# Attention block in float32: one of GpSimd's ten chunk additions per group moved to VectorE, with new instruction orders

## The edit

VectorE computes `probs[8] + probs[9]`, the first addition of the second half, into `chunk_sum` ("Q" in REDUCE_STEPS), where GpSimd did it before. GpSimd's addition of chunk 10, which continues the same tile, waits for the new semaphore `dve_added`; so does ScalarE before it overwrites the ring slots of chunks 8 and 9. The last group is as before. The orders of all four engines are new: the same numbers of s, u, w, t and T, in other places.

```diff
-STEPS = ("ssususu", "suussusuwuu", "ssuussu", "suwusususu",
-         "suwuussusuwuuu", "sssuwusuu", "sssuuwusuu", "ssusutusu",
-         "ssususu", "susususwww", "susussuu", "swwsuuss",
-         "suusuwusuus", "sususwwwsT", "ssuusws", "suuusstsu")
+STEPS = ("uususussu", "suwusususu", "suwusussu", "susususu",
+         "suwusussuu", "suwusussuu", "ssususu", "sutusussuu",
+         "swsusuusw", "ssuususwwww", "ssuususww", "susuussu",
+         "suswsuuus", "ssuwusus", "susuuwwTsus", "suusutuss")
...
-ADD_ORDER = ((14, 1), (1, 0), (2, 0), (15, 1), (3, 0), (4, 0), (5, 0), (6, 0), (9, 0), (10, 0), (7, 0), (11, 0),
-             (12, 0), (13, 0))
+ADD_ORDER = ((14, 1), (1, 0), (15, 1), (2, 0), (3, 0), (4, 0), (5, 0), (6, 0), (10, 0), (7, 0), (11, 0), (12, 0), (13, 0))
+
+ON_DVE = 9
...
 REDUCE_STEPS = ("rrrrrrrrrrrrrrrrrrrrrrrrrrrrrrr"
-                "rrrrrrrrrrSIrrDrrrrrrrrrrrrrOrNL"
-                "rrrrrr")
-
-
-EXP_STEPS = ("eeeeeeeeeeeeeeeeeeeekeeeeeeeeeee"
-                "eeeeeeeeeeeeeeeeoeeeeeeeeeeneeee"
+                "rrrrSrrrIrrrQrrrrrrrrDrrrrrrrrrN"
+                "OLrrrrr")
+
+
+EXP_STEPS = ("eeeeeeeeeeeeeeeeeeeeeeeeeeeekeee"
+                "eeeeeeeeeeeeeeeeeeeeeeoeeeeeneee"
                 "eee")
...
-        ADDS = sum(end - start - JOINS for start, end in zip(SUM_STARTS, SUM_ENDS))
+        ADDS = sum(end - start - JOINS for start, end in zip(SUM_STARTS, SUM_ENDS)) - 1
...
+            elif c in (ON_DVE - 1, ON_DVE):
+                eng.wait_ge(dve_added, g + 1)
...
+            def add_pair(g):
+
+                n = g * SUMS + sum_of(ON_DVE)
+                wait(dve, den_done, n - 1)
+                dve.wait_ge(exp_done, HG * (g * KC + ON_DVE + 1))
+                nc.vector.tensor_tensor(chunk_sum[:, n % 2, :], probs[:, (ON_DVE - 1) % PRING, :],
+                                        probs[:, ON_DVE % PRING, :], ALU.add).then_inc(dve_added, 1)
...
+                    elif what == "Q":
+                        add_pair(g)
```

More of the change, by code:

```diff
@@ L231, in build @@
         added = sem("added")
+        dve_added = sem("dve_added")
         joined = [sem(f"joined{b}") for b in range(2)]
```

## The computation

```python
def attn(x, w_attn, w_out):                      # x: (1, 2048, 512), 16 query heads of 32, one k and one v head
    q, k, v = jnp.split(x @ w_attn.T, [512, 544], axis=2)
    ...                                          # q, k rotated by cos, sin of the position
    scores = jnp.einsum('bhqd,bkd->bhqk', q, k) * 32 ** (-0.5)
    attn = softmax(scores, axis=-1)
    out = jnp.einsum('bhqk,bkd->bhqd', attn, v).transpose(0, 2, 1, 3).reshape(B, T, 512)
    return out @ w_out.T

x = x + layernorm(attn(layernorm(x), w_attn, w_out))
x = x + layernorm(layernorm(x) @ (weight * scale[:, None]).T + bias)
```

## Where the time went without the edit

| what | value |
| --- | --- |
| median of 3 runs | 1045.16 us (1044.6 to 1045.23) |
| the profiled execution | 1045.52 us, span 1043.7 us |
| TensorE (PE) busy | 1006.9 us, 96% |
| VectorE (DVE) busy | 863.4 us, 83% |
| ScalarE (ACT) busy | 662.8 us, 64% |
| GpSimd (POOL) busy | 825.6 us, 79% |
| chain that ended last | PE 69%, POOL 11%, DVE 8%, issue 8%, DMA 2% |
| max transposes ("T", L966) | 16, started from 123.0 to 880.8 us |

### Profiler output for the unedited kernel

How to read it: one execution, slowest core, us unless ns; L and a number is a source line. 1 busy time by engine, 2 the same in 40 slices (tenths; PEclk the granted TensorE clock), 3 DMA queues, 4 the chain that set the end, 5 groups by cost and what they waited for, 6 DMA issues and landing times.

```text
span 1043.7 us, 15547 instructions
## 1 busy us (share of the span) xinstructions
PE 1006.9 (96%) x5360; PEld 563.6 (54%) x5360; DVE 863.4 (83%) x1505; ACT 662.8 (64%) x1257; POOL 825.6 (79%) x283
## 2 busy tenths in 40 slices
PE   5999999999999999999999999999999999999994
PEld 4995454555454455555555455454545454347883
DVE  5999996979797978888888888887879798777774
ACT  4551176676766676766676666676667666855653
POOL 1342089999999999999999999999999999323442
PEclk9996599999999999999999999999999999999998
DMA  4240004455545554545354545454545454256621
GB/s 149 62 141 0 17 16 98 96 107 101 107 98 107 99 105 89 112 82 112 81 117 86 119 89 118 86 117 81 112 82 112 82 122 82 41 142 181 181 90 51
DMA packets 44967, 101.01 MB, mean 97 GB/s; under 512 B 5984, under 2 KB 23008, under 8 KB 37344
## 3 DMA queue, kind: packets, MB, share of 16 engines
q0 software_dynamic: 8496, 61.87, 29.7%
q1 hardware_dynamic: 36400, 38.23, 13.2%
HBM read 12.78 MB, written 4.19 MB: 16 GB/s over the span
## 4 chain that ended last, share of the span: by engine, by line
PE 69%; POOL 11%; DVE 8%; issue 8%; DMA 2%; ACT 1%; SPq 0%; POOLq 0%; ACTq 0%; DVEq 0%
PE ps L919 19%; PE ps L978 19%; PE o_ps L987 17%; PE ps L880 9%; POOL chunk_sum L483 9%; DVE max_part L685 3%; DVE chunk_sum L826 3%; PE den_ps L995 2%; DVE max_part L690 1%; PE ps L870 1%; DMA chunk_sum<-probs 1%; POOL chunk_sum L481 1%; POOL o_t L507 1%; DMA x_in<-x 1%; PE o_ps L870 1%
## 5 line engine op out<-in xcount | busy, mean ns | idle before, releaser
L690 DVE TENSOR_REDUCE max_part<-ps 128x1 f32<-128x512 f32 x960 | 595.8, 682 | 78.6 <-PE ps L919 78.3
L604 ACT ACTIVATE probs<-ps 128x512 f32<-128x512 f32 x960 | 506.4, 603 | 235.7 <-PE ps L978 229.4
L483 POOL TENSOR_TENSOR chunk_sum<-chunk_sum,probs 128x2048 f32<-128x2048 f32 x121 | 566.2, 4680 | 7.2
L978 PE MATMUL ps<-q_op,k_op 98*128 98x512 f32 x1024 | 370.4, 414 | 2.0 <-ACT probs L604 1.0
L919 PE MATMUL ps<-k_op,q_op 96*128 96x512 f32 x960 | 364.1, 418 | 0.9
L978 PEld LDWEIGHTS ps<-q_op,k_op 98*128 98x128 f32 x1024 | 190.1, 189 | 144.7 <-ACT probs L604 58.8
L919 PEld LDWEIGHTS ps<-k_op,q_op 96*128 96x128 f32 x960 | 178.8, 190 | 148.3 <-DVE max_part L690 105.9
L987 PE MATMUL o_ps<-probs,v_sb 128*32 128x512 f32 x2048 | 256.7, 601 | 0.0
L483 POOL TENSOR_TENSOR chunk_sum<-probs 128x2048 f32<-128x2048 f32 x30 | 141.8, 4727 | 40.4 <-ACT probs L604 39.8
L987 PEld LDWEIGHTS o_ps<-probs,v_sb 128*32 128x32 f32 x2048 | 48.5, 108 | 100.0 <-issue 51.0
L454 POOL TENSOR_TENSOR q_rot<-rot_a,rot_b 128x512 f32<-128x512 f32 x16 | 20.7, 1296 | 57.0 <-DVE rot_b L732 57.0
(11 more groups left out here) (79 smaller groups left out, 783.5 us busy)
## 6 DMA issues: line engine op xcount, KB each, us to landing
chunk_sum<-probs POOLq DMA_DIRECT2D x59, 1024.0 KB, 7.2
q_op<-q_hi SPq DMA_DIRECT2D x128, 64.0 KB, 2.1
x_in<-x SPq DMA_DIRECT2D x16, 256.0 KB, 2.6
q_op<-q_lo SPq DMA_DIRECT2D x64, 64.0 KB, 2.0
att_t<-q_hi SPq DMA_DIRECT2D x16, 256.0 KB, 3.3
att_t<-q_lo SPq DMA_DIRECT2D x16, 256.0 KB, 3.5
xe_in<-x SPq DMA_DIRECT2D x16, 256.0 KB, 2.9
out<-o_t SPq DMA_DIRECT2D x16, 256.0 KB, 2.3
```

What stands on the lines that cost most here:

```text
L483: nc.gpsimd.tensor_tensor(at, probs[:, start % PRING, :] if k == start + 1 else at, probs[:, k % PRING, :], ALU.add).then_inc(added, 1)
L604: nc.scalar.activation(probs[:, c % PRING, h * QB:(h + 1) * QB], ps[:, (HG * KC * g + n) % ROOMS, :], ACT.Exp, scale=SCALE).then_inc(exp_d ...
L690: nc.vector.tensor_reduce(max_part[:, k // KB, k % KB:k % KB + 1], unit_room((g - 1) * TURNED + k), AX.X, ALU.max).then_inc(mx_reduced, 1)
L978: nc.tensor.matmul(dst, k_op[:, c * P:(c + 1) * P], q_op[g % QBUFS][:, h, :], start=True, stop=True).then_inc(qk_done, 1)
```

## Measured

The edit cost 1.1% of the run time.

The changed kernel takes 1056.7 us (median of 4 runs, 1051.89 to 1059.51) against 1044.97 us before; the ratio is 1.0109 with a 95% interval of 1.0089 to 1.0129. It is 1.1% slower, where 0.7% faster was forecast. Its runs lie 7.6 us apart, those of before 0.6 us. The profiled execution is the fastest of the four: 1051.89 us, span 1050.0 us.

What follows compares the result with a forecast made beforehand. The prediction took GpSimd as nearly full and TensorE as the only bound after the change; of at most 0.75 us a group, 11 us over 15 groups, it took 60%, 7 us, off 1044.97 us: 1038 us, range 1033 to 1050.

Steps and rivals of the forecast that it cites:

- GpSimd nearly full, with TensorE close behind: Kernel before: GpSimd's ten additions, four DMA issues and short gaps fill a group's 50.65 us; TensorE needs about 49.9 us.
- TensorE's own need: Tiles, chunks of w and t and 13 switches take TensorE about 49.9 us a group, unchanged by the new order.
- at most 0.75 us could be won: Small TensorE stalls make up the other 0.75 us a group; over 15 groups 11 us could be won.
- 60% of too large a gain: Of the 11 us at most, 60% was taken, 7 us, as VectorE is tight in the first eight steps.
- Takes 4.7 us from GpSimd, which then has about 4 us to spare: Moving one addition to VectorE takes 4.7 us a group from GpSimd, leaving it about 4 us to spare.
- TensorE becomes the only bound: After the change only TensorE limits a group, so at most 0.75 us a group can be won.
- The rival named: VectorE's and GpSimd's additions exclude each other, holding VectorE up to 7 us: 1060 us; held less likely, slower 0.18 overall.
- the short tail of one addition: When VectorE's addition is due, only the tail of GpSimd's addition of chunk 5 was expected in the way.
- VectorE tight, but with about 48 of 50 us: VectorE's load a group: reductions and small work about 43 us, waiting for maxima 2, the addition 2.3.

## Looking back

### Why the prediction was wrong

The forecast was 1038 us, 0.7% faster, with 1033 to 1050 us as the range; 1056.7 us were measured. The main cause of the loss: the sum of the second half of each group reaches TensorE too late. It ends in two accumulating transfers of 1 MB (of chunks 14 and 15) in a row into the same tile, and TensorE waits for the second to land, by 1.0 us a group in the mean. With the first of the two transfers cut to a quarter (three of the four heads then lack chunk 14), and nothing else changed, the kernel took 1037.9 us, 19 us less.

- **What bounded the kernel before: GpSimd nearly full, with TensorE close behind.** Both were nearly full, but that GpSimd held TensorE back is not shown. GpSimd's ten additions and four issues filled the 50.65 us of a group with less than 1 us to spare. Yet in thirteen groups of that trace TensorE waited for a sum once, for 0.6 us, and the chain of work from 300 to 480 us goes over TensorE, with 5% for one transfer. No run has the new orders with all ten additions left on GpSimd, so what the moved addition itself gained stays open.
- **TensorE's own need, estimated at 49.9 us a group, so that at most 0.75 us could be won.** Too low: the counts and times given for it (129 tiles at 0.23 us, 18 chunks of w and t at 0.86, 13 switches at 0.35) add up to 49.7, and where nothing is waited for, the new order takes 50.2 us. So only 0.45 us a group could be won. With the shortened transfer each group took 50.21 us and the kernel was 0.7% faster than before. That this is the 7 us of the forecast is partly luck: 60% of too large a gain was taken for a tight VectorE, and in that run no wait for VectorE shows.
- **"Takes 4.7 us from GpSimd, which then has about 4 us to spare", and so "TensorE becomes the only bound".** This is the step that failed. I counted GpSimd's load and not the chain that its work is part of. In the changed kernel GpSimd is 68 us less busy in all, yet in a group in the middle of the run it waits 1.4 us for the exponentials of chunk 10, 1.1 us for those of chunk 1, and 2.7 us for the transfer of chunk 14 to land before it may issue that of chunk 15. From the addition of chunk 10, 14.9 us after the total, the path runs over three more additions and two transfers, 9.2 us from issue to issue and 7.0 us from the second issue to its landing, back to the next total: 36.3 us. The sum, 51.2 us, is the measured period; TensorE's own work would need 50.2. Before, GpSimd began with chunk 10 11.4 us after the total and not 14.9, and the last transfer had landed 1.1 to 2.5 us before its total in 13 of 14 groups. The diff showed both halves of this: the transfer of chunk 15 moved up to follow chunk 14's with one addition between them, and chunk 10's scores stand behind four w. I read it for engine loads only.
- **The rival named: VectorE's addition and GpSimd's exclude each other, and VectorE is held up to 7 us.** The exclusion came in every group, with a median of 4.97 us for an addition that takes 2.3 us alone; less than the 7 us of the rival, more than the short tail of one addition that I held for likely. It was not the cost. With the addition replaced by a memset of 85 ns at the same place the kernel took 1056.9 us, the same. TensorE had four w to work on, and its trace has no wait for VectorE in these groups. In two kernels where VectorE's addition ran alone, in 2.3 us, in every group but the first (the orders of before with the addition moved, and chunk 15's transfer issued one addition later), the time was worse, 1081.5 and 1116.4 us. The time of the rival, 1060 us, was near the measured one, for another reason.
- **VectorE tight, but with about 48 of 50 us.** Its terms (43, 2 and 2.3 us) add up to 47.3. In the changed order it held up. It is no general result: the same addition in the orders of before took 1081.5 us, since VectorE, with transposes, addition and division in one stretch, freed no bank and TensorE waited 1.4 us in each group. And with the total over the second half moved twelve tiles later, and one of VectorE's transposes with it (1053.7 us), no group took less than 50.9 us, 0.75 us more than the changed kernel could do; the maxima, denser without the total among them, are the likely cause.
- **The spread of the measured time.** The profiled run, with 51.21 us a group, is at 1051.9 us; the median is 4.8 us above it. A wait of TensorE of 1.9 us brought the granted clock from 1.00 to 0.50 in the run with the memset, and one of 1.8 us in the changed kernel left it at 1.00. Where it fell behind a wait of 1.9 us, the stretch of 28.8 us that followed took 30.4 us. The slower runs have a mean clock of 0.968 to 0.971, the fastest 0.977. That the falls explain the whole of the 4.8 us is likely but was not shown, as only the fastest run of the changed kernel has a trace.

What stays open: which order would give the 50.2 us a group with the transfers whole. Two w moved behind chunk 10 brought the start of the chain forward by 0.4 us only (1052.0 us, not clearly better), because VectorE's addition then ended the wait, and it waits for GpSimd's addition before it; that loop of GpSimd, transfer and VectorE alone took 50.4 us where it was read, and more where the transfer landed later. Chunk 15's transfer one addition later made it 1116.4 us.

### What to carry to other kernels

When work is taken from a full engine, don't stop at its new load: follow the result it makes from its first input to its reader once around the loop, with transfers from issue to landing, and compare that sum with the new period. In this kernel the second of two accumulating transfers into one tile is issued only when the first has landed, so their latencies add (9.2 + 7.0 us here); what waits for the last of them includes the buffers that it reads. A wait on TensorE can cost more than its length, since the clock may fall behind it: 1.6 us more after a wait of 1.9 us.

### What the runs showed of the hardware

- Accumulating transfers of 1 MB from SBUF to SBUF landed 6.9 to 9.2 us after their issue (median 7.1) in the changed kernel; with one in four cut to a quarter of that size the shortest was 3.3 us.
- Of two waits of TensorE of nearly the same length one let the clock fall and one did not: after 1.81 us (total at 402.22 us, changed kernel) it stayed at 1.00, after 1.94 us (total at 196.89 us, addition replaced) it was 0.50 two microseconds later. After a wait of 4.9 us in the same run the stretch to the next total took 32.99 us for 28.8. With the addition moved and the orders of before, waits of 1.4 us were followed by a clock of 0.50 to 0.62 in eight groups and of 1.00 in five.
- VectorE's addition with both inputs in SBUF took 2.27 us alone and up to 5.24 us beside GpSimd's additions in the groups, ending 2.2 us after the GpSimd addition in whose time it had started.
